# Nine tables for all tiles and two late ones, with a new order on TensorE behind the lookups

**Profile.** How to read it: one execution, slowest core, us unless ns; L and a number is a source line. 1 busy time by engine, 2 the same in 40 slices (tenths; PEclk the granted TensorE clock), 3 DMA queues, 4 the chain that set the end, 5 groups by cost and what they waited for, 6 DMA issues and landing times.

```text
span 105.0 us, 3380 instructions
## 1 busy us (share of the span) xinstructions
PE 95.1 (91%) x1454; PEld 77.3 (74%) x1454; DVE 61.8 (59%) x97; ACT 59.1 (56%) x101; POOL 61.6 (59%) x69
## 2 busy tenths in 40 slices
PE   3999999999999999999989978998799869897991
PEld 3598775768877788866879859777697759775880
DVE  2299599999999999999960270036300660026201
ACT  5199799999999999999340522400321042602140
POOL 3778777787777878778777777777777100000000
PEclk9999999999999999999999999999999999999999
DMA  0589999999999999999512211222122100000000
GB/s 25 144 215 256 226 233 229 208 265 221 252 224 210 224 226 204 258 254 370 173 37 64 61 52 50 56 50 56 50 58 69 36 6 0 0 6 6 0 0 1
DMA packets 6840, 13.32 MB, mean 127 GB/s; under 512 B 1917, under 2 KB 3326, under 8 KB 6826
## 3 DMA queue, kind: packets, MB, share of 16 engines
q1 hardware_dynamic: 4872, 9.11, 36.4%
q0 software_dynamic: 1952, 4.00, 15.8%
q10 hardware_dynamic: 2, 0.00, 0.0%
HBM read 13.11 MB, written 0.00 MB: 125 GB/s over the span
## 4 chain that ended last, share of the span: by engine, by line
PE 39%; DVE 28%; issue 18%; DMA 7%; ACT 2%; SPq 2%; DVEq 0%; ACTq 0%
PE ps_gram L341 12%; PE ps_h L378 11%; DVE onehot L590 11%; DVE table_lo L577 9%; DMA table_raw<-in_tbl 6%; PE ps_h L397 5%; DVE gramT L607 3%; PE ps_h L318 3%; DVE z L616 3%; PE ps_gram L318 2%; PE ps_tp L397 2%; PE ps_z L350 2%; DMA ids_sb<-in_ids 2%; DVE zT L623 2%; PE ps_tp L328 1%
## 5 line engine op out<-in xcount | busy, mean ns | idle before, releaser
L289 POOL DMA_INDIRECT rows<-in_tbl,ids_sb x61 | 60.6, 994 | 19.6 <-issue 18.3
L590 DVE TENSOR_TENSOR onehot<-ids_bc,ps_z 125x1536 fp32r<-125x1536 int16 (+2 forms) x20 | 33.0, 1649 | 0.0
L318 PE MATMUL ps_gram<-onehot,table_hi 125*128 125x512 f32 x80 | 31.8, 412 | 0.7 <-DVE onehot L590 0.2
L318 PE MATMUL ps_gram<-onehot,table_lo 125*128 125x512 f32 x80 | 30.5, 395 | 0.0
L514 ACT COPY featT<-ps_tp 128x512 f32<-128x512 f32 (+3 forms) x17 | 9.8, 586 | 18.8 <-PE ps_tp L328 18.8
L318 PEld LDWEIGHTS ps_gram<-onehot,table_hi 125*128 125x128 f32 x80 | 15.3, 192 | 6.2 <-DVE onehot L590 3.3
L318 PEld LDWEIGHTS ps_gram<-onehot,table_lo 125*128 125x128 f32 x80 | 15.0, 188 | 3.5 <-DVE table_lo L577 0.7
L577 DVE TENSOR_TENSOR table_lo<-table_raw,table_hi 125x512 fp32r<-125x512 f32 x22 | 15.0, 680 | 1.3 <-ACT table_hi L477 1.3
L489 ACT ACTIVATE away<-ids_bc,vnr 125x512 f32<-125x512 int16 (+1 forms) x22 | 14.4, 715 | 0.0
L341 PE MATMUL ps_gram<-featT 128*26 128x26 f32 x1024 | 12.7, 193 | 1.6 <-issue 0.7
L341 PEld LDWEIGHTS ps_gram<-featT 128*26 128x26 f32 x1024 | 10.7, 107 | 4.5 <-issue 3.0
(11 more groups left out here) (55 smaller groups left out, 62.8 us busy)
## 6 DMA issues: line engine op xcount, KB each, us to landing
table_raw<-in_tbl SPq DMA_DIRECT2D x10, 448.0 KB
w<-in_W SPq DMA_DIRECT2D x6, 256.0 KB, 5.7
ids_bc<-in_ids_lookup SPq DMA_DIRECT2D x10, 128.0 KB, 7.2
rows<-in_tbl,ids_sb POOLq DMA_INDIRECT x61, 6.2
table_raw<-in_tbl SPq DMA_DIRECT2D x10, 52.0 KB
table_raw<-in_tbl SPq DMA_DIRECT2D x2, 224.0 KB
denseT<-in_denseT SPq DMA_DIRECT2D x1, 256.0 KB, 7.9
b2w<-in_b2w SPq DMA_DIRECT2D x1, 256.0 KB, 6.7
```

What stands on the lines that cost most here:

```text
L289: nc.gpsimd.indirect_dma_start(out=rows[:, t % ROWB, n, :], out_offset=None, in_=tables[f], in_offset=bass.IndirectOffsetOnAxis(ap=ids_sb[ ...
L318: last = nc.tensor.matmul(table_bank[k][:, at:B], (table_hi, table_lo)[part][:, k % 2, c, :], onehot[:, k % 2, c, at:B], start=n == 0, sto ...
L590: nc.vector.tensor_tensor(onehot[:, k % 2, c:end, at:B], (ids_ps if k == 0 else ids_of(k)).rearrange("k (o b) -> k o b", o=1).broadcast_to ...
```

**Old kernel.**

| What | Value |
|---|---|
| Time, median of 3 runs | 110.11 us (109.84 to 110.42) |
| Profiled execution: its own time | 106.81 us |
| Profiled execution: span of the trace | 105.0 us |
| PE (TensorE matmul) busy | 95.1 us, 91% |
| PEld (weight load) busy | 77.3 us, 74% |
| DVE (VectorE) busy | 61.8 us, 59% |
| ACT (ScalarE) busy | 59.1 us, 56% |
| POOL (GpSimd) busy | 61.6 us, 59% |
| Chain that ended last: PE, DVE, issue, DMA, ACT | 39%, 28%, 18%, 7%, 2% |

**Computes.**

```python
e = stack([tbl_f[ids[:, f]] for f in range(26)], axis=1)         # 512 x 26 x 128
combined = concatenate([e, r_dense_x[:, None, :]], axis=1)       # 512 x 27 x 128
interact = einsum('bfd,bgd->bfg', combined, combined)
z = interact[:, triu_i, triu_j]                                  # 351 pairs a sample
h = maximum(concatenate([z, r_dense_x], axis=1) @ W_top1 + b_top1, 0)   # 479 -> 512
h = maximum(h @ W_top2 + b_top2, 0)                              # 512 -> 256
y = h @ W_top3                                                   # 256 -> 1
```

**Change tried.** The tenth lookup joins the eleventh as a late one (tiles 1 to 3 alone), and tile 0 gathers that table, 62 gathers in all. Behind nine lookups TensorE does tile 0's gram; the two late lookups stand behind the gram and behind the pairs of tile 0. Layer two, the dense part of layer one and the groups of transposes get other places, and the lists of ScalarE and VectorE follow. Of the small matmuls that run ahead of the first lookup, 2 instead of 5 stand before the ids' spread, and 10 instead of 12 behind it.

```diff
-FULL = 10
+FULL = 9
-WARM = [5, 12]
+WARM = [2, 10]
-GROUPS = [[4, 4, 4, 4], [4, 4, 4, 3], [4, 4, 4, 3], [4, 4, 4, 2, 1]]
+GROUPS = [[4, 4, 4, 4, 1], [4, 4, 4, 3], [4, 4, 4, 3], [4, 4, 4, 2, 1]]
-GROUPS_AFTER = {2: [0], 3: [1], 4: [2], 5: [3], 7: [4], 8: [5], 9: [6]}
-DENSE_AFTER = 6
+GROUPS_AFTER = {1: [0], 2: [1], 3: [2], 4: [3, 4], 6: [5], 7: [6]}
...
-        table_bank = [ps_gram[:, k % 2, :] for k in range(FULL)] + [ps_h2_bank]
+        table_bank = [ps_gram[:, k % 2, :] for k in range(FULL)] + [ps_h1[1][:, :, :].rearrange("d t p -> d (t p)"), ps_h2_bank]
...
@@ TensorE, behind lookup(k) and its groups for k in range(FULL) @@
-                if k == DENSE_AFTER:
-                    layer1_dense(0)
+            transpose_group(FIRST[2] - 2)
+            layer1_dense(0)
             gram(0, 0)
+            transpose_group(FIRST[2] - 1)
+            gram(0, 1)
             lookup(FULL)
-            gram(0, 1)
-            transpose_group(FIRST[2] - 1)
-            layer1_dense(1)
             transpose_group(FIRST[2])
             transpose_z(0)
+            layer1_dense(1)
+            pairs(0)
+            lookup(FULL + 1)
             transpose_group(FIRST[2] + 1)
-            pairs(0)
+            layer2(0)
             gram(1, 0)
-            layer2(0)
             gram(1, 1)
+            transpose_group(FIRST[2] + 2)
             layer1_dense(2)
-            transpose_group(FIRST[2] + 2)
+            transpose_group(FIRST[2] + 3)
             transpose_z(1)
-            transpose_group(FIRST[2] + 3)
             pairs(1)
             gram(2, 0)
+            gram(2, 1)
             layer2(1)
-            gram(2, 1)
+            transpose_group(FIRST[3])
+            transpose_z(2)
             layer1_dense(TILES - 1, range(C1 // 2))
-            transpose_group(FIRST[3])
             transpose_group(FIRST[3] + 1)
-            transpose_z(2)
-            pe.wait_ge(zT_done, TILES - 1)
-            for c in range(ZC):
-                layer1_pairs(2, c)
-                transpose_group(FIRST[3] + 2 + c)
+            pairs(2)
+            transpose_group(FIRST[3] + 2)
+            layer2(2)
+            transpose_group(FIRST[3] + 3)
+            transpose_group(FIRST[3] + 4)
             t = TILES - 1
             gram(t, 0)
-            layer2(t - 1)
             gram(t, 1)
...
@@ ScalarE, behind the loop over the full tables @@
             write_onehot(FULL)
+            write_away(FULL + 1)
             copy_table(FULL - 1)
-            for n in GROUPS_AFTER[FULL - 1]:
-                copy_group(n)
+            copy_group(FIRST[2] - 2)
+            split_hi(FULL + 1)
+            write_onehot(FULL + 1)
+            copy_group(FIRST[2] - 1)
+            copy_dense(slice(1, TILES))
             copy_table(FULL)
-            copy_dense(slice(1, TILES))
...
@@ VectorE, behind table 0 @@
-            for k in range(1, NL):
+            for k in range(1, NL - 1):
                 table(k)
+            write_onehot(NL - 1, 0)
+            split_lo(NL - 1, 0)
             transpose_gram(0)
             pack_pairs(0)
+            write_onehot(NL - 1, VD)
+            split_lo(NL - 1, LOC)
             copy_zT(0)
             finish(0)
```

More of the change, by code:

```diff
@@ L367, in layer1_dense @@
                     pe.wait_ge(w1_dense_in, 16)
+                elif t == 1:
+                    pe.wait_ge(table_used, FULL + 1)
                 elif 2 <= t < TILES - 1 or columns[-1] < C1 // 2:
@@ L392, in layer2 @@
                     pe.wait_ge(w2_in, 16 * C1 // 2)
+                    pe.wait_ge(table_used, NL)
                 elif t < TILES - 1:
@@ L546, in _ @@
             write_onehot(FULL)
+            write_away(FULL + 1)
             copy_table(FULL - 1)
-            for n in GROUPS_AFTER[FULL - 1]:
-                copy_group(n)
+            copy_group(FIRST[2] - 2)
[3 more added lines that the diff above has]
+            copy_dense(slice(1, TILES))
             copy_table(FULL)
-            copy_dense(slice(1, TILES))
-            for n in range(FIRST[2] - 1, FIRST[2] + 2):
-                copy_group(n)
+            copy_group(FIRST[2])
             relu1(0)
+            copy_table(FULL + 1)
+            copy_group(FIRST[2] + 1)
             copy_group(FIRST[2] + 2)
@@ L557, in _ @@
             relu1(1)
-            for n in range(FIRST[3], FIRST[4]):
+            copy_group(FIRST[3])
+            copy_group(FIRST[3] + 1)
+            relu1(2)
+            for n in range(FIRST[3] + 2, FIRST[4]):
                 copy_group(n)
-            relu1(2)
             t = TILES - 1
@@ L592, in write_onehot @@
                     (ids_ps if k == 0 else ids_of(k)).rearrange("k (o b) -> k o b", o=1).broadcast_to(part),
-                    (vnr[0:VK] if k == 0 else vnr_ps)[:, c:end].rearrange("k (c o) -> k c o", o=1).broadcast_to(part),
+                    (vnr[0:VK] if k in (0, NL - 1) else vnr_ps)[:, c:end].rearrange("k (c o) -> k c o", o=1).broadcast_to(part),
                     ALU.is_equal).then_inc(onehot_dve, 1)
```

**Predicted.** The prediction took VectorE to pace the lookups from the second table on. Gains of 2.7 us up to tile 1's gram and 1.2 us from layer two summed to 3.9 us off 110.11, so 106.2 us, range 104.7 to 108.2.

**Outcome.** Slower: a run takes 4.7% more time than it did.

The change made the kernel slower. The median of ten runs is 114.07 us (112.2 to 116.94) against 109.43 us before (106.66 to 110.42). The ratio is 1.0471, with a 95% interval of 1.0334 to 1.0608. The profiled execution after took 113.45 us, its span is 111.6 us instead of 105.0.

The account below looks back on a forecast made before the run.

Parts of the forecast that it names:

- the lookups are paced by VectorE: From the second table on, VectorE takes 4.53 us a table; it gets tile 0's gram near 52.6 instead of 59.78 us.
- the earlier spread of the ids: At the start, the ids' spread comes about 1.1 us earlier, gaining almost nothing: the second table's transfer lands at 11.1 us.
- a gram at 1.5 us a half: On TensorE, the two halves of tile 0's gram take 1.5 us each, and tile 1's gram takes 3.1 us.
- layer two of tile 1, moved behind tile 2's gram: This 1.93 us leaves the middle of tile 2's gram and overfills VectorE's next gap; 1.2 us net gained.
- the clock might fall: TensorE's clock falls to 1.2 GHz for the first two lookups, 3.7 us more each, giving 113.6 us; chance of slower 0.07.
- the 62nd gather is in time: The 62nd gather, near 82 us, lands before its transpose.

**Why the prediction was wrong.**

The forecast was 106.2 us, 3.9 us faster. The kernel became 4.6 us slower by the medians (114.07 beside 109.43 us), and the span grew by 6.6 us. The main cause, by the trace, is the supply of instructions to TensorE: with the two halves of a gram back to back it uses up code faster than new blocks arrive. It stood still for 4.58 us in the four grams (0.43 us in the kernel before), and the granted clock fell twice there, which cost about 1.6 us more. The second cause is the order on VectorE, about 2.4 us by the trace.

The order is the one that a run took out whole: with VectorE taking tile 2's gram ahead of the end of tile 1, and nothing else changed, the median was 109.43 us, level with the 109.71 of the kernel before beside it (the ratio is still 1.027), though TensorE's stops were still there (5.46 us). No run took the stops out of the changed kernel without moving other waits. So that the stops weigh more than the order is a reading of traces and not shown by the times.

- **That the lookups are paced by VectorE, so that tile 0's gram can start earlier behind nine of them: right.** It was handed over at 55.82 instead of 59.78 us. The forecast said 52.6 (its own terms add up to 52.8). Of the difference 1.43 us are the stop inside that gram, 0.45 us a wait for a gather ahead of the group between its halves, about 0.5 us the second half beside its stop (1.98 us instead of 1.5), 0.35 us a later end of the lookups, 0.28 us the hand-over.
- **That the earlier spread of the ids buys almost nothing: right.** The high half of the second table was begun at 11.66 us, 0.5 us later than before, when its transfer had landed.
- **The step that failed first: a gram at 1.5 us a half, also with the halves back to back.** The 1.5 us fit the first half of tile 0's gram, with a lookup between the halves (1.52 us). In tile 1 the halves of the kernel before took 1.80 and 1.96 us, with layer two between them, so the figure was low there by 0.7 us for the gram. And what stood between the halves was taken as a delay in the middle of the gram; it was also the time in which the next block of code arrived. Tile 1's gram, put at 3.1 us, took 4.7, of which 0.77 us are the stop; that of tile 3 took 4.6, of which 2.07 us are the stop. Ten useless matmuls between the halves of the last gram, 2.04 us of work, cut its stop from 2.07 to 0.35 us, kept the clock at full to the end and cost nothing (median 113.83 beside 114.07 us). In the kernel before, layer two moved out from between the halves of that one gram, and nothing else, lengthened its stop from 0.43 to 1.89 us and the stretch to the end by 2.6 us. And 64 more instructions ahead of the grams moved two of the stops exactly 32 matmuls earlier.
- **That layer two of tile 1, moved behind tile 2's gram, fills VectorE's gap: wrong.** VectorE's list has the end of tile 1, which needs that layer two, ahead of the transpose of tile 2's gram. So the gap was filled by a wait: VectorE took the gram at 87.12 us, 2.8 us after its end. The list stood in the code and was not followed. With the end of tile 1 put behind the packing of tile 2, VectorE took the gram at 84.14 us, and the span fell from 111.6 to 109.1 us.
- **That the clock might fall: right in kind, wrong in place.** The forecast feared it for the first two lookups, with five fewer small matmuls ahead of them, at 3.7 us each. In the profiled execution they ran at full clock. In that of the run with ten useless matmuls in the last gram the clock did fall in the second lookup (a mean of 0.53 from 13.9 to 17.5 us), and the ninth lookup still ended at 48.25 us, beside 48.42; so the price was not paid there. The clock that cost time fell at the stops: the mean granted was 0.71 from 52.1 to 55.8 us and 0.84 from 101.2 us to the end. The first of the two late lookups, behind the stop of tile 0, took 3.72 instead of 2.98 us, and the stretch from the last gram to the end 10.3 instead of 9.4: about 1.6 us.
- **That the 62nd gather is in time: right.** TensorE waited for no gather in tile 3, though the last one was issued at 84.7 us. The gathers were late elsewhere: 0.45 us for a group of tile 1's rows, which the change had put between the halves of tile 0's gram.

The sum, from a forecast span of 105.0 - 3.9 = 101.1 us: stops 4.15 beyond the 0.43 of before, order 2.4, clock 1.6, the grams of tiles 0 and 1 beside their stops 1.4, gather 0.45, later lookups 0.35, in all about 10.4 of the 10.5 us that were missed. These are readings of one trace and may overlap, so that they come out so close is in part luck.

Shown by runs: that the stops are tied to blocks of instructions and grow when the halves stand together, and that VectorE's order costs time of its own. Only argued: how long a block takes from the boundary ahead of it (2.1 to 4.1 us at the four stops). Open: what the rest of the change is worth without both causes. With other work put back between the halves of all grams the kernel took 110.92 us (median), a ratio of 1.040 to before; that kernel had 1.06 us of stop in tile 0, a fall of the clock, and waits from the new lists. The nine tables and the fewer small matmuls were not tried alone.

**What to carry to other kernels.**

Count instructions as well as microseconds when many tiny matmuls stand together: here half a gram, 256 instructions, was used up in 1.3 to 2.1 us, and a stop in mid-gram ended 2.1 to 4.1 us after the boundary of the block ahead of it. Longer matmuls between the two halves took up that time: ten of them that served nothing, 2.04 us of work, shortened a stop from 2.07 to 0.35 us. An "issue" gap that has no wait in the program, and that comes at equal numbers of instructions, is the sign; useless long matmuls in the suspected place are a test that takes one run. And whenever work moves on one engine, follow every other engine's list for what it waits for ahead of the next step.

**What was not expected of the hardware.**

TensorE stood still for up to 2.34 us in mid-stream with its operands ready, at places set by the number of instructions (distances of about 253 recorded weight loads and matmuls, or multiples), and went on 1.31 to 1.59 us after a 16 KB packet of instructions had landed, at 21 stops in seven traces. One matmul of the gram is recorded as two weight loads and two matmuls (1,024 records for 512 calls), so it uses up code twice as fast as its program text says. And the kernel before had such a stop of 1.75 us in tile 0 in the one execution traced with layer two of tile 2 moved, and none there in its own, with nothing changed ahead of that place.
